# Codes issued ahead of scales, V pieces into the wait for maxima, maxima turned one head later, linear weights loaded into the probabilities' place

### What is the reference?

```python
x = layernorm(x + x @ (W * block_mask).T)                  # sublayer 1
Wg, Wu, Wd = NF4[codes] * scales                           # 4-bit codes, one scale for 64 inputs
x = layernorm(x + (silu(x @ Wg.T) * (x @ Wu.T)) @ Wd.T)    # sublayer 2, 1024 -> 2752 -> 1024
q, k, v = rotary(x @ wq), rotary(x @ wk), x @ wv           # sublayer 3, 32 heads of 32
p = softmax(where(causal, q @ k.T * scale, lowest))
x = layernorm(x + (p @ v) @ wo)
w = softmax(sum((x @ Wq.T) * (x @ Wk.T), per expert) / sqrt(32))     # sublayer 4, 8 experts of rank 16
x = layernorm(x + x @ W.T + b + sum(w * (x @ A.T) @ Bm.T, over experts))
```

### What was edited?

- The decoder's loads: the codes of unit u + 1 are issued ahead of the scales of unit u.
- Eight more chunks of the last column in sublayer 2 stand ahead of the transposes that wait for the last scaled unit.
- Eight V pieces instead of five stand ahead of the loop over heads, three more of them before the maxima scores of head 9; the V pieces end three heads earlier (head 15), and the splitting of the output weights starts three heads earlier.
- The turn of the maxima of groups 1 to 3 moves from heads 5, 13, 21 to heads 6, 14, 22, behind the second scores of that head, and ScalarE's copy behind that head's exponentials. The outputs stand ahead of the maxima scores within a head.
- The first six pieces of sublayer 4's linear stage (five of W, one of B) are loaded into the buffer of the probabilities once all heads are out, three of them ahead of the last four expert pieces; the others keep the ring. The bias is loaded at the start of sublayer 3 into a free tile of x.

```diff
@@ -242,6 +242,8 @@
 
             sp.wait_ge(self.ramp_ready, (u - self.CODES) * self.RAMPS + self.RAMP_3)
         sp.dma_start(self.code_of(u), self.codes[u]).then_inc(self.code_loaded[u % self.CODES], 16)
+
+    def load_scale(self, sp, u):
         if u >= 2:
             sp.wait_ge(self.scaled, u - 1)
         for h in range(2):
@@ -428,10 +430,14 @@
                         sp.dma_start(w_raw[:, k % RAW, :], weight[k]).then_inc(w_loaded[k % RAW], 16)
                     if k in unit_after:
                         weights.load(sp, unit_after[k])
+                        weights.load_scale(sp, unit_after[k])
 
                 sp.wait_ge(sums_ready, KT)
+                weights.load(sp, IN_X)
                 for u in range(IN_X, UNITS):
-                    weights.load(sp, u)
+                    if u + 1 < UNITS:
+                        weights.load(sp, u + 1)
+                    weights.load_scale(sp, u)
 
                 for u in range(2):
                     sp.wait_ge(weights.w_lo, UNITS - 1 + u)
@@ -867,11 +873,10 @@
                     mm.then_inc(value_done, 1)
 
                 in_first = KT - split_k
-                last_products(0, range(in_first))
+                last_products(0, range(in_first + KT))
                 pe.wait_ge(weights.scaled, UNITS)
                 for j in range(TURNED_EARLY):
                     turn(j)
-                last_products(0, range(in_first, in_first + KT))
                 turn(LAST_J - 1)
                 last_products(0, range(in_first + KT, CH)).then_inc(tail_ready, 1)
                 last_products(1, range(4))
@@ -1040,7 +1045,7 @@
     QK_UNITS, FIRST_QK = 2 * QK_GROUPS, units.FIRST_QK
     FOUR = 4
     PROBS = 2 * FOUR
-    V_GROUPS, V_PARTS, V_BEFORE = 2, 3, 5
+    V_GROUPS, V_PARTS, V_BEFORE = 2, 3, 8
     V_HEADS = V_GROUPS * TILES * V_PARTS - V_BEFORE
     PIECES_AT = V_HEADS + 1
 
@@ -1049,6 +1054,7 @@
     O_IN = {21: ((1, (1,), 0),), 22: ((1, (1,), 1),), 23: ((0, (0, 1), 0),), 24: ((0, (0, 1), 1),), 25: ((0, (0, 1), 2),),
             26: ((0, (0, 1), 3),), 27: ((1, (1,), 2), (1, (1,), 3)), 28: ((0, (0, 1), 4),), 29: ((1, (1,), 4),),
             31: ((0, (0, 1), 5),)}
+    turned_at = {(g + 1) * GROUP - AHEAD: g for g in range(1, HEADS // GROUP)}
     SCALE = float(1.0 / np.sqrt(np.float64(DK)))
     OWN_N = len(OWN_TILES)
     K_AT = N_Q + N_H
@@ -1066,13 +1072,16 @@
 
 
         raw_stages = stage[:].rearrange("p (s n) -> p s n", n=D)
-        raw = lambda p: raw_stages[:, (p + 2) % STAGES, 0:width(p)]
+        LIN_EARLY, LIN_FIRST = 6, 3
         w = units.w
         square = [t.rearrange("p (k n) -> p k n", n=D) for t in (wide[:], xT[:].rearrange("p c k t -> p (c k t)"))]
         rows = o_rows[:].rearrange("p (s c a t) -> p s c a t", s=2, c=2, a=2)
         oT = o_rows[:].rearrange("p (c k t) -> p c k t", c=2, t=OWN)
 
         early = prob[:].rearrange("p s a b t -> p (s a b t)")
+        early_piece = lambda p: LIN <= p < LIN + LIN_EARLY
+        raw = lambda p: (early[:, (p - LIN) * D:(p - LIN + 1) * D] if early_piece(p)
+                         else raw_stages[:, (ring.index(p) + 2) % STAGES, 0:width(p)])
         q_table = early[:, 0:2 * OWN].rearrange("p (i n) -> p i n", i=2)
         k_table = early[:, 2 * OWN:2 * OWN + 2 * SEQ].rearrange("p (i n) -> p i n", i=2)
         rot = early[:, 2 * OWN + 2 * SEQ:2 * OWN + 6 * SEQ].rearrange("p (i n) -> p i n", i=4)
@@ -1083,7 +1092,7 @@
         b = o_rows[:, 0:2 * D].rearrange("p (c n) -> p c n", c=2)
         hT = o_rows[:, 2 * D:2 * D + OWN_N * 2 * P].rearrange("p (n c t) -> p n c t", n=OWN_N, c=2)
 
-        bias_sb, prod, h = v_sb[:, 0, :], v_sb[:, 1, 0:N_Q], v_sb[:, 2, 0:OWN_N * N_H].rearrange("p (n r) -> p n r", n=OWN_N)
+        bias_sb, prod, h = x[:, 1, :], v_sb[:, 1, 0:N_Q], v_sb[:, 2, 0:OWN_N * N_H].rearrange("p (n r) -> p n r", n=OWN_N)
         tiny = v_sb[:, 3, 0:OWN_N * 2 * EXPERTS + OWN_N * 4]
         score, expert = (tiny[:, at * OWN_N * EXPERTS:(at + 1) * OWN_N * EXPERTS].rearrange("p (n e) -> p n e", n=OWN_N)
                          for at in range(2))
@@ -1105,6 +1114,7 @@
         k_ready, exp_ready, group_out, inv_ready, head_ready, head_hi, head_lo = (
             sem(n) for n in ("k_ready", "exp_ready", "group_out", "inv_ready", "head_ready", "head_hi", "head_lo"))
         piece_loaded = [sem(f"piece_loaded{s}") for s in range(STAGES)]
+        early_loaded = [sem(f"early_loaded{s}") for s in range(LIN_EARLY)]
         bias_loaded, piece_hi, piece_lo = sem("bias_loaded"), sem("piece_hi"), sem("piece_lo")
         o_ready, o_added = sem("o_ready"), sem("o_added")
         x_turned, x_hi, x_lo = sem("x_turned"), sem("x_hi"), sem("x_lo")
@@ -1126,6 +1136,11 @@
         pieces += [(ap["lin_w"][kt], lin(HI, kt), lin(LO, kt)) for kt in range(KT // 2, KT)]
         width = lambda p: N_QHK if QHK <= p < LIN else D
 
+        ring = [p for p in range(PIECES) if not early_piece(p)]
+        ring_before = lambda p: ring[ring.index(p) - STAGES]
+        loaded_of = lambda p: early_loaded[p - LIN] if early_piece(p) else piece_loaded[ring.index(p) % STAGES]
+        loads_of = lambda p: 1 if early_piece(p) else ring.index(p) // STAGES + 1
+
         with nc.Block() as block:
             @block.sync
             def _(sp):
@@ -1141,15 +1156,19 @@
                     if p < STAGES:
 
                         sp.wait_ge(units.lo, 2 * (units.UNITS - 2 + p // 2) + 2)
+                    elif early_piece(p):
+
+                        sp.wait_ge(group_out, HEADS // FOUR)
                     else:
-                        sp.wait_ge(piece_lo, p - STAGES + 1)
-                    sp.dma_start(raw(p), pieces[p][0]).then_inc(piece_loaded[p % STAGES], 16)
+                        sp.wait_ge(piece_lo, ring_before(p) + 1)
+                    sp.dma_start(raw(p), pieces[p][0]).then_inc(loaded_of(p), 16)
 
                 sp.dma_start(q_table, ap["q_tables"].rearrange("i p n -> p i n")).then_inc(table_loaded, 16)
                 sp.dma_start(k_table, ap["k_tables"].rearrange("i p n -> p i n")).then_inc(table_loaded, 16)
                 sp.dma_start(row[PART_ROWS:SCORE_ROWS, :], ap["key_bias"]).then_inc(row_loaded, 16)
                 units.load(sp, 4)
                 units.load(sp, 5)
+                sp.dma_start(bias_sb, ap["bias"].to_broadcast([P, D])).then_inc(bias_loaded, 16)
                 group_after = {1: 0, 2: 1, 4: 2, 6: 3}
                 for q in range(QK_UNITS):
                     dst = k_out if q % 2 else q_out
@@ -1167,12 +1186,14 @@
                     load_piece(p)
                 for n in range(HEAD_SLOTS, HEADS // HEADS_PER_LOAD):
                     load_group(n)
-                for p in range(STAGES, PIECES):
+                for p in range(STAGES, QHK + STAGES):
                     load_piece(p)
-                    if p == LIN:
-
-                        sp.wait_ge(group_out, HEADS // FOUR)
-                        sp.dma_start(bias_sb, ap["bias"].to_broadcast([P, D])).then_inc(bias_loaded, 16)
+                for p in range(LIN, LIN + LIN_FIRST):
+                    load_piece(p)
+                for p in range(QHK + STAGES, LIN):
+                    load_piece(p)
+                for p in range(LIN + LIN_FIRST, PIECES):
+                    load_piece(p)
                 for n in range(OWN_N):
                     for half, normalized in enumerate((ln.x_ready, ln.x_ready_v)):
                         cols = slice(half * BANK, (half + 1) * BANK)
@@ -1221,7 +1242,7 @@
                     a.copy(oT[:, HI, f, :], o[:, f % 2, :]).then_inc(head_hi, 1)
 
                 def piece_part(p):
-                    act.wait_ge(piece_loaded[p % STAGES], 16 * (p // STAGES + 1))
+                    act.wait_ge(loaded_of(p), 16 * loads_of(p))
                     if p == 0:
 
                         act.wait_ge(v_done, V_GROUPS * TILES)
@@ -1252,13 +1273,14 @@
                         maxima.place(act, 0)
                     units.split_hi(act, q + 4)
                     outputs(q)
-                take_v(0)
+                for m in range(V_BEFORE // V_PARTS):
+                    take_v(m)
                 for i in range(HEADS):
                     if i < V_HEADS and (i + V_BEFORE) % V_PARTS == V_PARTS - 1:
                         take_v((i + V_BEFORE) // V_PARTS)
                     exponentials(i)
-                    if (i + AHEAD) % GROUP == GROUP - 1 and i + AHEAD < HEADS:
-                        maxima.place(act, (i + AHEAD) // GROUP)
+                    if i in turned_at:
+                        maxima.place(act, turned_at[i])
                     if i % FOUR == 1 and i >= 2 * FOUR:
                         head_part(i // FOUR - 2)
                     if 0 <= i - PIECES_AT < QHK:
@@ -1603,19 +1625,19 @@
                 maxima.turn(pe, 0)
                 v_chunk(2)
                 maxima.scores(pe, 8)
-                v_chunk(3)
-                v_chunk(4)
+                for c in range(3, V_BEFORE):
+                    v_chunk(c)
```

(8 more changed lines are left out.)

### What did one profiled run look like?

One profiled execution on the slowest core, in us unless ns is written; L12 is line 12 of the kernel. 1 busy time (PEld: TensorE's weight loads), 2 busy tenths in 40 slices (PEclk: granted clock), 3 DMA queues, 4 the chain that ended last, 5 costly groups with the idle time before them and its releaser, 6 DMA issues. The chain is left out here.

```text
span 728.1 us, 10224 instructions; the slowest of 8 cores (714.6 to 728.1 us)
## 1 busy us (share of the span) xinstructions
PE 676.7 (93%) x3844; PEld 565.9 (78%) x3844; DVE 540.6 (74%) x735; ACT 456.8 (63%) x566; POOL 418.4 (57%) x303
## 2 busy tenths in 40 slices
PE   6988989999999999999999988999997999897895
PEld 6766868888887888887888788988887776675784
DVE  2579799998988999988888886126785467558735
ACT  1555799998899999987998843323333334534511
POOL 3587288877878888867565573169797222220200
PEclk9999999999999999999999999999998999899887
DMA  7975267677776777778777843056996940415501
GB/s 199 281 231 128 59 193 190 195 203 191 185 182 185 208 193 197 192 173 183 183 186 179 194 145 108 11 173 196 274 295 189 258 107 1 136 55 162 199 1 58
DMA packets 36835, 121.55 MB, mean 167 GB/s; under 512 B 5521, under 2 KB 7857, under 8 KB 34482
## 3 DMA queue, kind: packets, MB, share of 16 engines
q1 hardware_dynamic: 36434, 120.09, 60.5%
q10 hardware_dynamic: 352, 0.82, 0.4%
HBM read 113.51 MB, written 7.34 MB: 166 GB/s over the span
## 5 line engine op out<-in xcount | busy, mean ns | idle before, releaser
L741 PE MATMUL l_ps<-xT,nf_w 128*128 128x512 f32 (+1 forms) x1080 | 238.1, 382 | 5.9 <-DVE l_prod L618 2.3
L741 PEld LDWEIGHTS l_ps<-xT,nf_w 128*128 128x128 f32 x1080 | 197.1, 189 | 46.7 <-issue 3.0
L325 POOL TENSOR_TENSOR nf_w<-stage,nf_w 128x1024 fp32r<-128x1024 f32 x65 | 157.3, 2420 | 7.1 <-DVE l_ln_small L134 2.0
L321 POOL CAST nf_w<-stage 128x1024 fp32r<-128x1024 f32 x65 | 69.5, 1070 | 96.6 <-DVE stage L314 91.7
L817 PE MATMUL l_ps<-l_inter,nf_w 128*128 128x512 f32 x462 | 105.5, 390 | 0.7 <-POOL l_inter L679 0.4
L817 PEld LDWEIGHTS l_ps<-l_inter,nf_w 128*128 128x128 f32 x462 | 86.6, 188 | 19.4 <-POOL l_inter L679 0.8
L302 DVE SCALAR_TENSOR_TENSOR l_ps<-nf_below,l_ps 128x1024 f32<-128x1024 f32 x61 | 74.8, 1226 | 20.5 <-ACT l_ps L293 19.9
L929 POOL TENSOR_TENSOR wide<-stage,wide 128x512 fp32r<-128x512 f32 x48 | 65.5, 1399 | 39.1 <-ACT wide L921 31.6
L293 ACT ACTIVATE l_ps<-nf_code 128x1024 f32<-128x1024 int32 x82 | 80.2, 1009 | 0.3 <-DVE stage L297 0.3
L308 DVE SCALAR_TENSOR_TENSOR l_ps<-stage,l_ps 128x1024 f32<-128x1024 f32 x61 | 75.0, 1229 | 6.4
L314 DVE TENSOR_TENSOR stage<-l_ps,nf_scale 128x1024 f32<-128x1024 f32 x61 | 74.6, 1224 | 2.1
(11 more groups left out here) (163 smaller groups left out, 1040.4 us busy)
## 6 DMA issues: line engine op xcount, KB each, us to landing
nf_scale<-in_scales SPq DMA_DIRECT2D x130, 256.0 KB, 4.7
nf_code<-in_codes SPq DMA_DIRECT2D x44, 512.0 KB, 5.5
stage<-in_qkv_w SPq DMA_DIRECT2D x12, 1024.0 KB, 7.5
v<-in_codes SPq DMA_DIRECT2D x21, 512.0 KB, 5.5
l_k<-between_k SPq DMA_DIRECT2D x24, 256.0 KB, 7.1
v<-in_attn_mask SPq DMA_DIRECT2D x8, 512.0 KB, 16.8
between_k<-o_rows SPq DMA_DIRECT2D x16, 256.0 KB, 4.6
stage<-in_o_w SPq DMA_DIRECT2D x8, 512.0 KB, 6.4
```

What stands on the lines that cost most here:

```text
L321: self.nc.gpsimd.tensor_copy(slot[:, HI, :], self.value(u)).then_inc(self.w_hi, 1)
L325: self.nc.gpsimd.tensor_tensor(slot[:, LO, :], self.value(u), slot[:, HI, :].bitcast(F32), ALU.subtract).then_inc(self.w_lo, 1)
L741: mm = nc.tensor.matmul(ps[:, m, tokens], nf_w[:, u % weights.W_SLOTS, wa, kt * P:(kt + 1) * P], xT[:, wb, kt, tokens], start=(kt == 0 and ...
```

### How fast was the old version?

| what | value |
|---|---|
| time, median of 3 runs | 735.67 us (732.97 to 735.96) |
| the profiled execution's own time | 729.85 us |
| its span on the slowest core (cores: 714.6 to 728.1) | 728.1 us |
| TensorE busy | 676.7 us (93%) |
| VectorE, ScalarE, GpSimd busy | 540.6, 456.8, 418.4 us |
| TensorE busy from 80 to 480 us | 389.88 of 400 us |
| TensorE busy from 680 to 728 us | 37.39 of 48 us, granted clock 0.79 |
| a head of the loop, second scores to second scores | 3.09 us (575.39 to 578.48) |

### Faster or slower?

The kernel now needs 1.3% less time.

The changed kernel takes 721.66 us (median of four runs, 718.88 to 724.49) against 734.32 us for the kernel before (728.94 to 735.96). The ratio worked out from the runs is 0.9871, 95% interval 0.9822 to 0.9921: 9.5 us of 734.3, with 5.8 to 13.1 us inside the interval. The two medians by themselves stand 12.7 us apart, which also lies inside it; the text goes by the ratio. Both kernels run again beside each other gave 0.9873 (0.9822 to 0.9925).

The account below looks back on a forecast made before the run. The prediction took TensorE, busy 93% of the span, to bound the kernel nearly everywhere the change acts. Its terms, 2 + 2.7 - 0.7 + 2.5 = 6.5 us, gave 729.2 us, with 724.5 to 734.0 us holding it 8 times in 10.

Parts of the forecast that it names:

- In sublayer 2 TensorE hardly waits for the decoder, so codes ahead of scales bring almost nothing by themselves.: Sublayer 2, decoder loads: issuing codes before scales was given almost no gain and no term in the sum.
- The transposes' one wait of 2.4 us is now covered by 24 products; I take 2 us.: Sublayer 2, wait for the last scaled unit: covered by moved products, some returning as their own wait; 2 us gained.
- V pieces in the wait ahead of head 9: Attention, 4.17 us wait before head 9's maxima scores: 3.1 us of products fill it, ScalarE's bank delays some; 2.7 us gained.
- Turns one head later: Attention: turn waits of 5.7 us mostly vanish, but second scores of heads 8, 16, 24 wait for the DMA; costs 0.7 us.
- The forecast's way to 740 us: Strongest slower case: row's DMA costs 4 us at all three group starts, early linear loads delay expert pieces 4 us.
- The linear stage: Kernel's end: early loads remove 2.9 us of waits for split pieces, less 0.4 us for expert pieces; 2.5 us gained.

### Why was the prediction right in direction and too small?

Forecast was 729.2 us, 6.5 us less than 735.67. Measured is a ratio of 0.9871, 9.5 us less; on 735.67 us that makes 726.2 us, inside the range of 724.5 to 734.0, while the median of the runs as it stands, 721.66 us, is 2.8 us below it. Faster was right, and by more than forecast.

The main cause is two parts of the change. Codes issued ahead of scales take out what some cores lost in sublayer 2: its longest duration on TensorE fell from 402.0 to 398.3 us, and with the old order alone put back it was 402.3 us against 397.6 us beside it. Linear weights loaded early take out the waits for split pieces at the end: where the clock was full both times (cores 1 to 3) the expert and linear stage fell from 43.5 to 40.5 us. In time, on a chip with a lower clock, the new order alone brought the slowest core from 773.1 to 770.2 us and the early linear loads alone from 773.1 to 769.5 us; putting the old order back into the whole change cost 2.0 to 2.5 us.

How the 9.5 us divide is not shown. More V pieces ahead of the heads gained 2.3 to 4.3 us alone in two runs and lost 5.9 us in a third, and all parts but the later turns together gained 5.3 us on that chip, less than their sum. In the mean of the eight cores of one profile each, 6.5 us were gained: 0.6 ahead of sublayer 2, 1.6 in it, 1.4 from there to the last second scores and 4.4 in the expert and linear stage, less 1.7 given back between the last scores and that stage; the last 0.2 us are behind it.

- **"In sublayer 2 TensorE hardly waits for the decoder, so codes ahead of scales bring almost nothing by themselves." This step failed.** It was read from the waits of core 5 (11.3 us in the stage, 8.0 us after), though that core's stage was the longest of the eight: half of what it lost shows as waits, the rest (2.8 us) as TensorE busy for longer with the same products, 391.6 us against 388.8. SyncE issues in order, so the codes of a unit stood behind the wait of the previous unit's scales for their slot, and ScalarE waited 13 to 31 us a core for codes. TensorE paid for it only on some cores: sublayer 2 lasted 396.1 to 397.3 us on cores 0 to 3 and 397.7 to 402.0 us on cores 4 to 7. With the new order ScalarE's waits for codes are 1.2 us on one core and none on the others, and the stage lasts 395.9 to 398.3 us. With the old order alone put back it lasts 396.2 to 402.3 us on the undisturbed cores. The worth is 1.6 to 1.9 us in the mean and 3.7 to 4.7 us on the core where it is longest. The Trainium skill, "DMA: Bandwidth & Descriptors", section "Anatomy of one DMA — SWDGE (gpsimd) path", says that a semaphore wait of a DMA happens on the issuing sequencer before dispatch, and DMA engines themselves don't wait; the trace agrees, as SyncE's queue stood 240.8 us at the issue of the scales on core 4, and a reorder of issues alone took ScalarE's waits for codes away on all eight cores.
- **"The transposes' one wait of 2.4 us is now covered by 24 products; I take 2 us." Wrong place.** Only two of eight cores had that wait (2.4 us on core 5, 1.4 us on core 7), two of the cores that lagged. It is gone after, but no run has the moved products alone. With them in place and the old order of loads put back, core 7 still took 402.3 us for the stage, so they don't recover the lag. The 2 us were right in size for the mean (1.6 us) by luck: they came from the step called worthless.
- **V pieces in the wait ahead of head 9: 2.7 us forecast.** The wait went from 5.2 us to 3.1 us in the mean, bank included, when this part was done alone: 2.1 us. But the turns and the row's DMA took 1.7 us of it back, as VectorE, which began to split the output weights three heads earlier, finished the last maxima later (longest turn 4.0 us instead of 3.3).
- **Turns one head later: a cost of 0.7 us forecast, by waits of 3, 3 and 1.5 us for the small DMA that writes a row of q, against 5.7 us saved.** These terms make a cost of 1.8 us, not 0.7. At head 8 the wait came, larger: 3.4 us in the mean and 4.7 us on the slowest core, where the DMA took 8.51 us and not the 6.87 us of core 5 before (on the other cores after, 5.58 to 7.94 us). At heads 16 and 24 it did not come at all. The turns' own wait fell from 5.7 to 1.7 us. With the turns alone put back the attention waits were 11.4 us against 9.9 us (11.2 against 10.1 on undisturbed cores): they save 1.1 to 1.5 us by the waits, but the times point both ways, so a gain in time is not shown. With the V pieces it makes 11.2 to 9.3 us, 1.9 us against 2.0 forecast for both: a sum right by luck, of two terms that were each off. The forecast's way to 740 us doesn't come out of its own terms either: waits of 4 us at three heads against the 5.7 us saved, and a loss of 4 us at the expert pieces, with the other terms kept, make 738.4 us. At one head of three the wait came, and the loss was 1.4 us.
- **The linear stage: 2.9 us less 0.4 us for the expert pieces forecast.** The mechanism was right, the give-back mis-sized. The waits for split pieces fell from 3.4 to 0.9 us (all cores), but the wait for the layer norm of tile 0 rose from 4.1 to 5.5 us: 1.4 us and not 0.4. ScalarE does that norm behind the last expert piece, whose load took 5.52 to 6.90 us on the eight cores instead of 3.65 to 4.86, now that three loads of 512 KB are issued ahead of it. The same growth is there with the early loads alone: 5.40 to 6.96 us for that load, and 19.2 to 20.8 us from the last scores to that turn.
- **The clock, which the forecast left out.** On core 5 the expert and linear stage, first product to last, took 47.9 us before, at a granted clock of 0.84 and then 0.81, and 40.5 us after at 1.00. On cores 1 to 3, at 1.00 both times, it went from 43.5 to 40.5 us. So up to 4.4 of the 7.4 us that core 5, the slowest before, gained here are clock, and up to 1.4 of the 4.4 us in the mean of the eight. No run shows whether fewer waits caused the higher clock.

### What carries over to other kernels?

Where the time is that of the slowest of eight cores, look at when each core reaches the end of a stage before calling a stage free: ScalarE's waits of 13 to 31 us for codes cost TensorE nothing on some cores (20.8 us on core 3) and 3.7 us on another (21.7 us on core 7). In a queue that issues in order, put the load whose slot is free (here the codes, with three slots) ahead of the load that waits for one (the scales, with two), and check what an early load shares its bandwidth with. Moving the point where two engines meet mostly moved the wait along the chain here (turns and row together 7.1 us on one core, and 6.7 us with the turn a head later), and filling a wait with work gave back 1.7 of 2.1 us further on; so follow the chain to its next wait before counting a gain.

### What was not expected of the hardware?

- The same work at a lower granted clock in the densest stage: 0.87 or 0.88 on cores 0 to 3 and 0.83 to 0.85 on cores 4 to 7 in the stretch from 80 to 320 us on one chip, against 0.99 to 1.00 in the first pair of profiles, and about 773 us instead of 734 us for the kernel before. Over the whole span the cores there had 0.88 to 0.91.
- One small DMA, a row of q (4 KB an issue), took 5.58 to 8.51 us from issue to landing on the chains of the eight cores after, and 6.87 us on core 5 before.
- The spans of undisturbed cores of one kernel scatter by 5.3 us (standard deviation, 46 cores of the kernel before), two thirds of the whole gain in the mean span (7.7 us on that chip).
